# Graph attention over 8192 nodes: first loads and turns reordered, adjacency matrix given in blocks of source rows

## The edit

The host hands over, beside the adjacency matrix, a copy in blocks: for row tile i, partition p holds the 64 source nodes p*64+t and for each the 128 rows of the tile, so that a comparison alone gives the stationary side and the stream transpose goes. W's two extra columns are made on TensorE (turn W and w_att, copy, multiply) in place of four reductions on VectorE. Groups 0 and 1 are turned and copied in pairs of tiles; turns and products of groups 1 to 6 stand in another order. The first loads are issued in another order, on other queues, and without a wait; 16 idle turns stand where there were 44 and 12. At the barrier the exponential and the scale are split in the first 8 tiles and the rest, e's two columns go with the low part, and the low products of a row come before the high ones.

```diff
-HIGH = PITCH
+LOW = PITCH
 
 GT = 4
 NG = NT // GT
 DC = GT // 2
 
-Q = 4
-QP = P // Q
-F = P // QP
-CW = N // Q
-PACK = 4
-CWORDS = CW // PACK
+F = 4
+CW = N // F
 PAIRS = NT // 2
 
 
-QUARTER_ORDER = (0, 2, 1, 3)
 RAW_TILES = 4
 RAW = RAW_TILES * F
 AHEAD = 6
...
 FIRST_ROWS = 3
 
 
-STATS_AHEAD = {2: (3,), 3: (4,), 4: (5,), 5: (6, 7), 6: (8,), 7: (9, 10), 8: (11, 12), 9: (13,), 10: (14,), 11: (15,)}
-EARLY_STEPS = {9: 3, 10: 1, 11: 2, 12: 3, 13: 3, 14: 3, 15: 5}
-LAST_STEPS = 4
+STATS_AHEAD = {3: (4,), 4: (5,), 5: (6,), 6: (7, 8), 7: (9, 10), 8: (11, 12), 9: (13,), 10: (14,), 11: (15,)}
+EARLY_STEPS = {9: 2, 10: 1, 11: 1, 12: 1, 13: 2, 14: 1, 15: 2}
+LAST_STEPS = 2
 
 
 LAST_PIECE = 12
...
 RSTD_STEPS = 5
 
 
-WARM_FIRST, WARM_SECOND = 44, 12
+WARM_FIRST = 16
+PAIRED = 2
 EPI_STEPS = 8
...
-        mask = sb("mask", [P, F, CW], F8)
-        turned = sb("turned", [P, RING, CWORDS // QP, F, QP], I32)
+        mask = sb("mask", [P, RING, NT, P], F8)
...
-        low, high = slots[:, :, 0:D], slots[:, :, HIGH:HIGH + D]
-        high_e = slots[:, :, HIGH:HIGH + D + 2]
-        e_high, e_low = slots[:, 0:NT, HIGH + D], slots[:, 0:NT, HIGH + D + 1]
-
-        words = mask[:].rearrange("p f c -> p (f c)").bitcast(I32).rearrange("p (f a t) -> p f t a", f=F, a=QP)
-        at = turned[:].rearrange("p h t f b -> p (h t f b)").bitcast(F8).rearrange("p (h t m r) -> p h t m r", h=RING, m=P, r=PACK)
+        high, low = slots[:, :, 0:D], slots[:, :, LOW:LOW + D]
+        low_e = slots[:, :, LOW:LOW + D + 2]
+        e_high, e_low = slots[:, 0:NT, LOW + D], slots[:, 0:NT, LOW + D + 1]
...
-        adj_quarters = adj.rearrange("(i f b) (q c) -> i q b f c", f=F, b=QP, q=Q)
-
-
         adj_rows = adj.rearrange("(p t) j -> t p j", t=NT)
         x_rows = x.rearrange("(p t) d -> t p d", t=NT)
         out_rows = out.rearrange("(p t) d -> t p d", t=NT)
 
         def load_tile(i, slot):
-            for q in QUARTER_ORDER:
-                nc.gpsimd.dma_start(raw[q * QP:(q + 1) * QP, F * slot:F * (slot + 1)], adj_quarters[i, q]).then_inc(raw_in[slot], 16)
+            for f in range(F):
+                nc.gpsimd.dma_start(raw[:, F * slot + f], edges[i, :, f * CW:(f + 1) * CW]).then_inc(raw_in[slot], 16)
...
             sp.dma_start(g_ext[:, 0:DC, 0:D], x_groups[0][:, 0:DC]).then_inc(x_first_in, 16)
-            sp.wait_ge(x_in[0], 16)
+            sp.dma_start(g_ext[:, DC:GT, 0:D], x_groups[0][:, DC:GT]).then_inc(x_in[0], 16)
+            sp.dma_start(w_ext[:, :, 0:D], w_fc.rearrange("(k p) d -> p k d", p=P)).then_inc(weights_in, 16)
             for g in range(1, NG):
                 sp.dma_start(g_ext[:, GT * g:GT * (g + 1), 0:D], x_groups[g]).then_inc(x_in[g], 16)
+                if g == 3:
+                    sp.dma_start(wa_b[:], w_att.partition_broadcast(P)).then_inc(biases_in, 16)
+                    sp.dma_start(b_all[:], b_fc.partition_broadcast(P)).then_inc(biases_in, 16)
+                    sp.dma_start(shift_terms[:, 0:1], b_att.partition_broadcast(P)).then_inc(biases_in, 16)
...
+            def turn_pair(g, m):
+                wait(pe, yt_ready, copies_before(g - 1) + KH * (m + 1) if g else 0)
+                for n in range(2 * m, 2 * m + 2):
+                    if n < DC:
+                        pe.wait_ge(y_dve, DC * g + n + 1)
+                    else:
+                        pe.wait_ge(y_act, (GT - DC) * g + n - DC + 1)
+                    for h in range(KH):
+                        mm = nc.tensor.transpose(turn_acc[:, m, (2 * h + n % 2) * P:(2 * h + n % 2 + 1) * P], y[:, g, n, h * P:(h + 1) * P], ident[:])
+                mm.then_inc(yt_psum, 1)
+
             def times_w(g, k, first=0, end=GT):
-                pe.wait_ge(yt_ready, KH * (g + 1))
+                if isinstance(g, int) and g < PAIRED:
+                    pe.wait_ge(yt_ready, copies_before(g) + KH * ((end + 1) // 2))
+                else:
+                    pe.wait_ge(yt_ready, copies_before(g + 1))
...
             idle_turns(spare, WARM_FIRST)
-            turn_by_tile(0, 0)
-            idle_turns(spare, WARM_SECOND)
+            pe.wait_ge(weights_in, 48)
+            for h in range(KH):
+                for k in range(KH):
+                    nc.tensor.transpose(w_turned_acc[:, h, k], w_ext[:, k, h * P:(h + 1) * P], ident[:])
+            nc.tensor.transpose(wa_turned_acc, wa_rows[:], ident[0:2 * KH, 0:2 * KH]).then_inc(w_turned_psum, 1)
+            pe.wait_ge(w_turned, 2)
+            for k in range(KH):
+                for h in range(KH):
+                    mm = nc.tensor.matmul(w_columns[:, k], w_t[:, h, k * P:(k + 1) * P], wa_cols[:, h::KH], start=(h == 0), stop=(h == KH - 1))
+            mm.then_inc(w_columns_psum, 1)
+            turn_pair(0, 0)
+            turn_pair(0, 1)
             pe.wait_ge(w_ready, 1)
-
-            for g, before in ((0, GT - 1), (1, GT // 2)):
-                times_w(g, g, end=before)
-                turn_by_tile(g + 1, 1 - g)
-                times_w(g, g, first=before)
-
+            times_w(0, 0, end=2)
+            times_w(0, 0, first=2, end=3)
+            turn_pair(1, 0)
+            times_w(0, 0, first=3)
+            turn_pair(1, 1)
+            times_w(1, 1, end=2)
+            times_w(1, 1, first=2, end=3)
+            turn_by_tile(2, 0)
+            times_w(1, 1, first=3)
+            times_w(2, 0, end=2)
+            turn_by_tile(3, 1)
+            times_w(2, 0, first=2)
+            times_w(3, 1, end=1)
+            turn_by_tile(4, 0)
+            times_w(3, 1, first=1)
+
+            turn(5, 1)
+            times_w(4, 0)
             pe.wait_ge(w_sq_ready, 1)
             pe.wait_ge(consts, 2)
             for k in range(KH):
                 mm = nc.tensor.matmul(side_acc[:, 0, 0:D], ones_n[:], w_sq[:, k], start=(k == 0), stop=(k == KH - 1))
             mm.then_inc(norms_psum, 1)
-            with pe.Fori(1, NG // 2 - 1) as w:
+            turn(6, 0)
+            times_w(5, 1)
+            with pe.Fori(3, NG // 2 - 1) as w:
...
-            def turned_tile(slot, t):
-                return at[:, slot, t // PACK, :, t % PACK]
-
             def low_product(bank, slot, t):
-                return nc.tensor.matmul(low_acc[:, bank, 0:D], turned_tile(slot, t), low[:, t], start=(t == 0), stop=(t == NT - 1))
+                return nc.tensor.matmul(low_acc[:, bank, 0:D + 2], mask[:, slot, t], low_e[:, t], start=(t == 0), stop=(t == NT - 1))
 
             def high_product(bank, slot, t):
-                return nc.tensor.matmul(acc[:, bank, 0:D + 2], turned_tile(slot, t), high_e[:, t], start=(t == 0), stop=(t == NT - 1))
-
-            pe.wait_ge(transposed, FIRST_ROWS * F)
-            pe.wait_ge(es_ready, 3)
+                return nc.tensor.matmul(acc[:, bank, 0:D], mask[:, slot, t], high[:, t], start=(t == 0), stop=(t == NT - 1))
+
+            pe.wait_ge(masked, FIRST_ROWS * F)
             for t in range(HIGH_FIRST):
                 pe.wait_ge(hi_ready, t + 1)
                 for row in range(FIRST_ROWS):
                     high_product(row, row, t)
+            pe.wait_ge(es_ready, 4)
...
-                    pe.wait_ge(transposed, F * (i + 1))
+                    pe.wait_ge(masked, F * (i + 1))
                     wait(pe, out_ready, i - RING + 1)
                     pe.nop(nofuse=True)
                     for t in range(NT):
+                        mm = low_product(bank, slot, t)
+                    mm.then_inc(summed_low, 1)
+                    for t in range(NT):
                         mm = high_product(bank, slot, t)
-                    mm.then_inc(summed_high, 1)
-                    for t in range(NT):
-                        mm = low_product(bank, slot, t)
                     mm.then_inc(summed, 1)
...
-            act.dma_start(g_ext[:, DC:GT, 0:D], x_groups[0][:, DC:GT]).then_inc(x_in[0], 16)
-            act.dma_start(w_ext[:, :, 0:D], w_fc.rearrange("(k p) d -> p k d", p=P)).then_inc(weights_in, 16)
-            act.dma_start(wa_b[:], w_att.partition_broadcast(P)).then_inc(weights_in, 16)
-            act.dma_start(b_all[:], b_fc.partition_broadcast(P)).then_inc(biases_in, 16)
-            act.dma_start(shift_terms[:, 0:1], b_att.partition_broadcast(P)).then_inc(biases_in, 16)
+            wa_halves = w_att.rearrange("(j h p) -> j h p", h=KH, p=P)
+            for j in range(2):
+                act.dma_start(wa_rows[KH * j:KH * (j + 1)], wa_halves[1 - j]).then_inc(weights_in, 16)
             act.preload_act_table(ACT.Sqrt)
             act.wait_ge(consts, 2)
 
...
                 act.wait_ge(g_psum, GT * g + 2 * m + 2)
                 nc.scalar.activation(g_ext[:, bass.ds(GT * g + 2 * m, 2), 0:NE], g_acc[:, 2 * m:2 * m + 2, 0:NE], ACT.Copy).then_inc(g_ready, 2)
 
+            def turned_pair(g, m):
+                act.wait_ge(yt_psum, KH * g + m + 1)
+                for h in range(KH):
+                    nc.scalar.activation(y_t[:, g, h, 2 * m * P:2 * (m + 1) * P], turn_acc[:, m, 2 * h * P:2 * (h + 1) * P], ACT.Relu,
```

(170 more changed lines are left out.)

2 lines of the change are left out of this document (1 added, 1 removed).

## The computation

```python
def _layernorm(x, axis=-1, eps=1e-5):
    m = jnp.mean(x, axis=axis, keepdims=True)
    v = jnp.var(x, axis=axis, keepdims=True)
    return (x - m) / jnp.sqrt(v + eps)

# N, D = 8192, 256; adj is 8192 x 8192 int32 of 0 and 1, sparse
h = jnp.maximum(_layernorm(x, axis=-1), 0.0)
H = h @ W_fc + b_fc
s_src = H @ w_att[:d]
s_dst = H @ w_att[d:]
scores = s_src[:, None] + s_dst[None, :] + b_att
scores = jnp.where(A > 0, scores, jnp.float32(NEG_INF))
alpha = jax.nn.softmax(scores, axis=1)
out = x + alpha @ H
```

## Baseline

| what | value |
|---|---|
| time, median of 3 runs | 989.07 us (988.83 to 989.67) |
| the profiled execution's own time | 989.91 us |
| its span | 988.2 us |
| PE busy | 981.1 us (99%) |
| DVE busy | 760.7 us (77%) |
| ACT busy | 87.4 us (9%) |
| chain that ended last, by engine | PE 99%, ACT 1% |
| of it, the products with low and high parts | 45% and 46% |
| adjacency loads | 256 of 512.0 KB, 71.1% of the DMA engines' span |

### Its profile

How to read it: one execution, slowest core, us unless ns; L and a number is a source line. 1 busy time by engine, 2 the same in 40 slices (tenths; PEclk the granted TensorE clock), 3 DMA queues, 4 the chain that set the end, 5 groups by cost and what they waited for, 6 DMA issues and landing times.

```text
span 988.2 us, 22430 instructions
## 1 busy us (share of the span) xinstructions
PE 981.1 (99%) x8648; PEld 873.8 (88%) x8648; DVE 760.7 (77%) x1431; ACT 87.4 (9%) x216; POOL 139.5 (14%) x262
## 2 busy tenths in 40 slices
PE   8999999999999999999999999999999999999998
PEld 7887888888888888888888888888888888888887
DVE  7999999997778777877787778777877778777611
ACT  5888500000000000000000000000000000000000
POOL 0310012111110111111111111111101110100000
PEclk9999999999999999999999999999999999999999
DMA  9999499999888888898889888988898889860000
GB/s 306 200 213 218 81 220 221 220 215 206 161 163 181 169 162 163 175 176 161 161 171 182 161 162 167 185 159 162 163 187 162 162 163 182 169 124 15 21 11 12
DMA packets 64487, 160.35 MB, mean 162 GB/s; under 512 B 6608, under 2 KB 31568, under 8 KB 64464
## 3 DMA queue, kind: packets, MB, share of 16 engines
q0 software_dynamic: 36864, 134.23, 71.1%
q1 hardware_dynamic: 26624, 24.91, 8.4%
q10 hardware_dynamic: 976, 0.92, 0.3%
HBM read 285.87 MB, written 8.39 MB: 298 GB/s over the span
## 4 chain that ended last, share of the span: by engine, by line
PE 99%; ACT 1%; issue 0%; DVE 0%; POOL 0%; ACTq 0%; DVEq 0%; POOLq 0%
PE acc L446 46%; PE low_acc L443 45%; PE acc L388 5%; PE low_acc L368 1%; PE low_acc L395 1%; PE low_acc L379 0%; ACT y_t L547 0%; ACT late L541 0%; ACT g_mem L555 0%; DVE late L854 0%; DVE g_mem L826 0%; DVE max_row L814 0%; ACT std L536 0%; ACT e L617 0%; PE low_acc L430 0%
## 5 line engine op out<-in xcount | busy, mean ns | idle before, releaser
L446 PE MATMUL acc<-g_mem,turned 128*128 128x258 f16 x4096 | 480.4, 273 | 0.5 <-DVE g_mem L826 0.5
L443 PE MATMUL low_acc<-g_mem,turned 128*128 128x256 f16 x4096 | 477.1, 273 | 0.0
L446 PEld LDWEIGHTS acc<-g_mem,turned 128*128 128x128 fp8e4 x4096 | 400.7, 98 | 50.5 <-issue 0.5
L443 PEld LDWEIGHTS low_acc<-g_mem,turned 128*128 128x128 fp8e4 x4096 | 400.8, 98 | 46.5
L757 DVE TENSOR_SCALAR mask<-raw 128x2048 fp8e4<-128x2048 bf16 x256 | 294.2, 1211 | 0.0
L762 DVE STREAM_TRANSPOSE turned<-mask 128x512 int32<-128x512 int32 x256 | 245.6, 1016 | 0.0
L261 POOL DMA_DIRECT2D raw<-adj x256 | 138.8, 544 | 730.2 <-DVE mask L757 659.2
L854 DVE SCALAR_TENSOR_TENSOR late<-low_acc,rden,late 128x256 f32<-128x256 f32 x64 | 31.0, 484 | 184.4 <-PE low_acc L443 183.8
L388 PE MATMUL acc<-w_ext,y_t 128*128 128x258 f32 x256 | 58.8, 381 | 0.6 <-ACT y_t L547 0.6
L388 PEld LDWEIGHTS acc<-w_ext,y_t 128*128 128x128 f32 x256 | 47.2, 190 | 7.5 <-ACT y_t L547 1.0
L849 DVE SCALAR_TENSOR_TENSOR late<-acc,rden,late 128x256 f32<-128x256 f32 x64 | 31.0, 484 | 2.2
(11 more groups left out here) (75 smaller groups left out, 136.0 us busy)
## 6 DMA issues: line engine op xcount, KB each, us to landing
raw<-adj POOLq DMA_DIRECT2D x256, 512.0 KB, 9.1
late<-x SPq DMA_DIRECT2D x64, 128.0 KB, 7.6
out<-late SPq DMA_DIRECT2D x64, 128.0 KB, 6.9
g_mem<-x SPq DMA_DIRECT2D x15, 512.0 KB, 8.7
g_mem<-x ACTq DMA_DIRECT2D x1, 256.0 KB, 4.0
g_mem<-x SPq DMA_DIRECT2D x1, 256.0 KB, 3.7
w_ext<-L_gnn_W_fc ACTq DMA_DIRECT2D x1, 256.0 KB, 4.2
wa_b<-L_gnn_w_att ACTq DMA_DIRECT2D x1, 256.0 KB, 4.3
```

Of the source, the lines that this page charges most:

```text
L443: return nc.tensor.matmul(low_acc[:, bank, 0:D], turned_tile(slot, t), low[:, t], start=(t == 0), stop=(t == NT - 1))
L446: return nc.tensor.matmul(acc[:, bank, 0:D + 2], turned_tile(slot, t), high_e[:, t], start=(t == 0), stop=(t == NT - 1))
```

## Timing with the edit

The kernel needs nearly the same time, 0.40% more.

The changed kernel takes 993.41 us (median of 6 runs, 991.88 to 994.09) against 989.31 us for the kernel before in the same runs: 1.0040 times the time, 95% interval 1.0030 to 1.0051, so 4.1 us slower. The profiled execution of it took 993.44 us with a span of 991.7 us, 3.5 us longer than the span before.

A forecast was written before the change was run, and what follows sets the result against it. TensorE was taken to bound the kernel nearly everywhere. Gains of 1.0 (first product), 1.2 (fewer waits) and 0.2 us (barrier) made 2.4 us off 989.07, giving 986.7 us, range 983.8 to 990.0.

The forecast's parts named there:

- the strongest way to a slower kernel: At the start, 16 idle turns leave TensorE at the slow pitch: about 4 us more, end near 991; slower by over 0.2%: 0.15.
- The row with 44 turns in 7.44 us: Start of the profile before: 44 idle turns at 169 ns each, the later 12 at 112 ns, cited for TensorE's slow pitch.
- The first product at about 10.6 us, 1.0 gained: At the start, the first product with W was to begin at about 10.6 us instead of 11.55, gaining 1.0 us.
- Fewer waits, another 1.2: Between the early groups, TensorE was to wait less than before, gaining another 1.2 us.
- The barrier, 0.2 us: At the barrier, the first product no longer waits for e_low, about 0.4 us sooner; low parts on VectorE limit this to 0.2.
- Nothing in the rows: In steady rows TensorE stays full at 109.5 ns a product, so taking 256 stream transposes from VectorE gains nothing.
- The terms forecast as gains, 2.4 us in all: Start and barrier: 1.0 us at the first product, 1.2 from fewer waits and 0.2 at the barrier.

## Review

### Why the prediction was wrong

**The main cause.** The kernel became slower because TensorE ran at half speed until 13.7 us of the span, where the kernel before had full speed from 7.1 us in its trace. The change leaves TensorE idle from 5.3 to 6.3 us and from 7.6 to 8.4 us while it waits for W and for ScalarE's copy, with 16 idle turns in front (of the identity against itself, whose output nobody reads) instead of 44 and none of the later 12. Putting idle turns back into those places, and changing nothing else, took the changed kernel from 993.41 to 991.00 us, 2.4 of the 4.1 us; taking them out of the kernel before made that one 1.9 us slower (991.16 us for 989.25).

What the traces show, in us of the span (the stage of G is taken to end where TensorE turns the extremes, the first step of the barrier):

| kernel traced | full speed from | first product with W | stage of G ends | last VectorE instruction | span |
|---|---|---|---|---|---|
| before | 7.14 | 11.55 | 83.53 | 985.18 | 988.2 |
| before, with the blocks alone | 5.69 | 10.84 | 82.64 | 984.30 | 987.8 |
| before, with 16 idle turns | 16.35 | 11.26 | 85.15 | 986.80 | 989.9 |
| changed | 13.66 | 12.24 | 86.42 | 987.95 | 991.7 |
| changed, idle turns put back | 5.18 | 10.77 | 84.27 | 985.80 | 989.3 |
| the same, norm's reduction later | 6.39 | 10.64 | 82.89 | 984.42 | 987.9 |

**The step that failed: half speed was put at nothing in the sum.** The prediction named it as the strongest way to a slower kernel, "about 4 us more" and an end near 991, gave a chance of 0.15 to slower by over 0.2%, and added up its likeliest time as if TensorE ran at full speed all along. The mechanism was named rightly; it cost 2.4 us, not 4. That 991 is nearer to the measured 993.41 than 986.7 is no merit of its working: the price was too high, the gains that it was set against did not come, and two losses that it did not name did. The row with 44 turns in 7.44 us held the warning: the useful work behind those turns started at full speed, and nothing said that it would with 28 of them gone. A change that cuts idle turns has to be charged for it first.

**"The first product at about 10.6 us, 1.0 gained."** It came at 12.24, 0.7 later than before. With idle turns filling the gaps it came at 10.64 and 10.77, so the end of the chain was foreseen rightly for full speed. The gain was not: the 11.55 us that it was measured from stood in an execution in which full speed came late. With the same start the first product came at 10.84 us in the kernel with the blocks alone and at 11.01 in the one with the blocks handed over and never read, so the new start is worth 0.1 to 0.4 us and not 1.0.

**"Fewer waits, another 1.2."** False: the waits changed places, and new ones came. The reduction of W's norms on VectorE stands behind group 6 and waited 2.31 us for a product that TensorE's new program reaches at 37.2 us; VectorE, which works in order, was late with the tiles of group 7 and TensorE waited, and again at 56.7 us. Moving that reduction one group down, with the idle turns in place, took off another 1.0 us (991.00 to 989.99). From first product to the end of the stage, that repaired kernel takes 72.3 us, and the kernel before with only the blocks takes 71.8: the 0.2 us gained at the start are more than lost again between the groups. In its trace TensorE still waits 0.37 us for ScalarE's copy of a turned group at 20.0 us and 0.36 for VectorE's centred tiles at 22.4; that these come from the new order was argued, not tested.

**"The barrier, 0.2 us."** The first row product starts 3.25 us behind the turning of the extremes in place of 3.46, the 0.2 that was said. Of this 0.12 us reach the end: from the turning of the extremes to the last VectorE instruction the four traced kernels with the new barrier and the new order of products take 901.53 to 901.55 us, the four with the old ones 901.65 or 901.66.

**"Nothing in the rows."** Right: 3835 products in 420 us before and after, although VectorE lost 234 us of work. The kernel with the blocks alone is one of the four at 901.65 or 901.66, so up to the last VectorE instruction the blocks change nothing. Nothing was said of the last store. With blocks in use its queue waited 1.7 to 2.0 us for it, without them 1.3; the blocks alone cost 0.65 us in the times, with an interval (0.9997 to 1.0015) that does not exclude none. With the blocks handed over but not read, the time was that of before (989.30 for 989.34). Why the store lands later is open.

**The sum.** 2.4 us (speed) + 1.0 (VectorE's wait for the norm) + 0.65 (blocks in use, mostly the last store; not settled) are 4.1 of the 4.1 us measured, and 0.65 us is also what the kernel with both repairs still took over the kernel before (989.99 for 989.34). The terms forecast as gains, 2.4 us in all, came to about nothing: 0.2 at the first product and 0.12 at the barrier, against 0.45 lost between the groups (the repaired kernel's trace against that of the blocks alone).

### What to carry to other kernels

Before cutting idle work or moving a load in front of TensorE, ask when it reaches full speed: measure the pitch of equal matmuls along the start, in more than one execution, and keep it busy up to there, with work for nothing if need be. When a product moves to a later place in TensorE's program, move its reader on VectorE or ScalarE as far, since everything behind the reader waits with it (2.31 us here). Taking work from an engine that only runs beside the bottleneck (here 234 us of VectorE) bought nothing, and an earlier start is worth only what the next stage's waits leave of it.

### What the runs showed of the hardware

TensorE started at half speed in every trace (0.21 us a turn) and went over to full speed (0.11) once. When it did, differs between executions of the same instructions: behind 44 turns from 1.66 us on, full speed came at 7.14, 5.69 and 5.64 us of the span. With 20 turns it came at 5.18 us, during the turns, in one trace (the pause of 0.9 us for W behind them did not take it back), and at 6.39, in the pause behind them, in another; the next four loads took 0.42 us in both. With 16 turns, a pause of 1.0 or 0.35 us for W and one of 0.75 for ScalarE's copy, those four loads took 0.71 and 0.72 us, and full speed came only at 13.66 and 14.09 us; in the kernel before with 16 turns and a pause of 2.7 us it came at 16.35. Whether the turns or the pauses decide was not tested. Turns against the identity were enough: in the three traces with 44 of them nothing else ran on TensorE before full speed came.

The record of the granted clock begins with full speed, so a windows view reads 1.00 also where the pitch is double; at the start the pitch has to be read.

The stationary side read contiguously or with a stride of 4 bytes made no difference to the 109.5 ns of an fp8 and float16 product. The last store's queue waited 1.3 us in the three traces without the blocks in use and 1.7 to 2.0 in the five with them; the cause is open.
